# Convolution products inside the router, a product handed to the next body, and 32-row spreads of the router weights

**Trace summary.** One profiled execution on the slowest core, in us unless ns is written; L12 is line 12 of the kernel. 1 busy time (PEld: TensorE's weight loads), 2 busy tenths in 40 slices (PEclk: granted clock), 3 DMA queues, 4 the chain that ended last, 5 costly groups with the idle time before them and its releaser, 6 DMA issues.

```text
span 784.4 us, 17364 instructions
## 1 busy us (share of the span) xinstructions
PE 663.3 (85%) x7032; PEld 405.9 (52%) x7032; DVE 500.4 (64%) x1178; ACT 422.3 (54%) x761; POOL 242.9 (31%) x382
## 2 busy tenths in 40 slices
PE   0666797799889997899889997999889988994795
PEld 0444565465556565556556555656546555553342
DVE  6655346775678567866677576865777567355653
ACT  1233463665476656565566546566556547554442
POOL 1133433332350524243252325152343235122000
PEclk9985699899999999999999999999999999996698
DMA  6450205020501214120510232120511000100011
GB/s 180 89 127 1 45 6 126 1 41 6 120 11 43 44 37 96 42 45 3 130 29 15 46 78 53 42 46 7 125 42 29 18 7 2 42 2 1 15 28 41
DMA packets 6511, 36.48 MB, mean 47 GB/s; under 512 B 1248, under 2 KB 1824, under 8 KB 5536
## 3 DMA queue, kind: packets, MB, share of 16 engines
q1 hardware_dynamic: 5152, 28.96, 16.6%
q0 software_dynamic: 1280, 6.42, 3.5%
HBM read 21.19 MB, written 6.42 MB: 35 GB/s over the span
## 4 chain that ended last, share of the span: by engine, by line
PE 59%; DVE 16%; ACT 13%; issue 4%; POOL 4%; DMA 2%; SPq 0%; DVEq 0%; ACTq 0%; POOLq 0%
PE pz L1297 9%; PE py L1281 6%; PE pc L1281 5%; PE pt L1156 5%; PE pc L1110 4%; PE pc L1144 4%; PE pt L1071 4%; ACT split L565 4%; ACT hid L607 3%; PE pb L1207 2%; PE pc L1318 2%; ACT L607 2%; PE pt L1247 2%; PE pb L1318 2%; DVE ss L830 2%
## 5 line engine op out<-in xcount | busy, mean ns | idle before, releaser
L607 ACT ACTIVATE hid<-pz 128x392 f32<-128x392 f32 x256 | 122.7, 503 | 71.4 <-PE pz L1297 69.1
L1297 PE MATMUL pz<-split,w 128*128 128x392 f16 x512 | 129.7, 340 | 23.2 <-ACT hid L607 14.7
L457 POOL TENSOR_TENSOR split_tok<-xln,split_tok 98x512 f16<-98x512 f32 x64 | 78.3, 1249 | 125.1 <-ACT split_tok L556 125.1
L980 DVE TENSOR_TENSOR hg<-pb,hid 128x392 f32<-128x392 f32 x128 | 72.1, 564 | 41.2 <-PE pb L1318 25.0
L980 DVE TENSOR_TENSOR hg<-pc,hid 128x392 f32<-128x392 f32 x128 | 71.9, 561 | 36.0 <-ACT hid L607 23.7
L438 POOL TENSOR_TENSOR xp<-xf,xp 64x784 f16<-64x784 f32 x30 | 48.1, 1634 | 146.2 <-ACT xp L514 146.2
L1297 PEld LDWEIGHTS pz<-split,w 128*128 128x128 f16 x512 | 35.6, 99 | 86.6 <-ACT hid L607 53.0
L575 ACT ACTIVATE expk<-pt 98x512 f32<-98x512 f32 x64 | 37.4, 596 | 54.8 <-PE pt L1156 54.8
L450 POOL TENSOR_TENSOR res<-res,cg 128x392 f32<-128x392 f32 x32 | 31.5, 1016 | 110.5 <-DVE cg L920 110.5
L1281 PE MATMUL pc<-hg,all 128*64 128x392 f32 x256 | 56.7, 522 | 9.0 <-DVE hg L980 9.0
L835 DVE TENSOR_TENSOR xln<-xc,root 98x504 f32<-98x504 f32 x64 | 48.8, 798 | 18.9 <-POOL root L477 18.6
(11 more groups left out here) (213 smaller groups left out, 1236.8 us busy)
## 6 DMA issues: line engine op xcount, KB each, us to landing
xf<-in_x SPq DMA_DIRECT2D x14, 784.0 KB, 8.2
res<-in_x SPq DMA_DIRECT2D x16, 392.0 KB, 11.4
out_y<-t POOLq DMA_DIRECT2D x16, 392.0 KB, 4.3
xs<-xp SPq DMA_DIRECT2D x8, 420.5 KB, 3.9
xs<-xp SPq DMA_DIRECT2D x8, 413.2 KB, 5.4
zsh<-zt SPq DMA_DIRECT2D x72, 12.7 KB
all<-in_pack SPq DMA_DIRECT2D x1, 907.5 KB, 10.0
xf<-in_x SPq DMA_DIRECT2D x2, 448.0 KB, 6.1
```

The costliest lines, as they stand in the source:

```text
L457: g.tensor_tensor(split_tok[:, t, C:P], xln[:, t, :], split_tok[:, t, 0:C], ALU.subtract).then_inc(done, 1)
L607: s.activation(hid[j % 4][:], pz[j % 2][:, 0:CK], ACT.Gelu, scale=1.0 / (TS * WS)).then_inc(h_act, 1)
L980: v.tensor_tensor(hg[j % 4][:], pw[j % 2][:, 0:CK], hid[j % 4][:], ALU.mult).then_inc(hg_ready, 1)
L1297: last = mm(pz[h][:, 0:CK], w1_16[:, part, p, :], split2[m.par][:, o:o + CK], start=(part == 0), stop=(part == 1))
```

**Timings so far.**

- median of 3 runs: 786.51 us (785.83 to 787.56)
- profiled execution: 786.21 us, its span 784.4 us
- mean granted TensorE clock: 0.944
- TensorE busy (matmul): 663.3 us, 85%
- TensorE busy (weight load): 405.9 us, 52%
- VectorE busy: 500.4 us, 64%
- ScalarE busy: 422.3 us, 54%
- GpSimd busy: 242.9 us, 31%
- instructions: 17364, of them 7032 matmuls

**Task.**

```python
x = x + _L0_conv_ref(_gn(x), L0_conv_weight, ...)   # conv3x3(x, w) * sigmoid(conv3x3(relu(conv3x3(x, se_w1)), se_w2))
t = _to_tokens(x)                                   # 3136 tokens of 64 channels
t = t + _L1_attn_ref(_ln_t(t), ...)                 # linear attention: softmax of the keys over the tokens, 4 heads of 32
t = t + _L1_ffn_ref(_ln_t(t), ...)

def _moe(tokens, router_w, w1, b1, w2, b2):         # _L1_ffn_ref, 8 experts of 64 x 64
    logits = tokens @ router_w.T
    rw, re = jax.lax.top_k(softmax(logits), 2)
    rw = rw / rw.sum(-1)
    combine = zeros(N, E).at[arange(N)[:, None], re].set(rw)
    out = tokens
    for e in range(E):
        out = out + combine[:, e:e + 1] * (gelu(tokens @ w1[e] + b1[e]) @ w2[e] + b2[e])
    return out
```

**Patch.** Three things. The router is cut in four parts: after its first twelve steps VectorE makes cg of chunks 0 and 1, after four more cg of chunks 2 and 3, and the last two parts stand in the fourth expert stage. The last second product of chunk 3 (and its sum into t2) moves into the next body's first expert stage. The transposed router weights are laid out so that each half's chunk lies in a strip of 32 rows; a spread is one matmul of 32 rows and 392 columns, where it was four of 128 rows and 98 columns, and the expert bias likewise. With it the order in an expert stage is by pairs: both spreads of a pair are issued together. Some of ScalarE's and VectorE's steps in the fourth stage stand one or two j later.

```diff
+SR = 4 * E
...
+R_SECOND = 16
+R_SHARE = 18
...
+def pipeline_late(body):
+
+    for it in range(-1, B + 1):
+        body(image(it + 1), image(it), image(it - 1), image(it - 2))
...
-                hidden(m, 3, {1: when(c, lambda: ln_square(c.n * 2, 0, first)),
+                hidden(m, 3, {1: when(c, lambda: ln_square(c.n * 2, 0, [0])),
+                              2: when(c, lambda: ln_square(c.n * 2, 0, [1])),
                               4: when(c, lambda: ln_square(c.n * 2, 0, [2])),
                               5: when(c, lambda: ln_square(c.n * 2, 0, [3])),
-                              6: when(c, lambda: ln_high(c.n * 2, [0])),
-                              7: when(c, lambda: ln_high(c.n * 2, [1]))})
+                              7: when(c, lambda: ln_high(c.n * 2, [0]))})
+                if c is not None:
+                    ln_high(c.n * 2, [1])
...
-                prep(v.memset(b2_16[:], 0.0))
-                for q in range(NQ):
-                    rows = slice(q * 4 * E, (q + 1) * 4 * E)
-                    prep(v.tensor_copy(b2_16[rows, q, :], b2_32[rows, :]))
+                prep(v.tensor_copy(b2_16[:], b2_32))
...
 
-            def router(a):
+            m1, k1, m2, gap, r1, k2, r2 = (top[:, i, :] for i in range(7))
+            order = desc_sb.unsqueeze(1).to_broadcast([TL, NT, E])
+
+            def router_first(a):
 
                 step = Chain(dve, r_chain, a.n * R_CHAIN)
-                m1, k1, m2, gap, r1, k2, r2 = (top[:, i, :] for i in range(7))
                 flat = "p t e -> p (t e)"
-                order = desc_sb.unsqueeze(1).to_broadcast([TL, NT, E])
                 for h in range(2):
 
                     dve.wait_ge(r_mm, a.n * 2 + h + 1)
-                    t = slice(h * NT // 2, (h + 1) * NT // 2)
+                    low, full = (x[:].rearrange("p (j h) e -> p h j e", h=2)[:, h] for x in (lgl, lg))
                     ps = pt[h][0:TL, 0:NT // 2 * 2 * E].rearrange("p (t k) -> p t k", k=2 * E)
-                    step(v.tensor_copy(lgl[:, t, :], ps[:, :, E:2 * E]))
-                    step(v.tensor_tensor(lg[:, t, :], ps[:, :, 0:E], lgl[:, t, :], ALU.add))
+                    step(v.tensor_copy(low, ps[:, :, E:2 * E]))
+                    step(v.tensor_tensor(full, ps[:, :, 0:E], low, ALU.add))
                 step(v.tensor_reduce(m1, lg[:], AX.X, ALU.max))
                 step(v.tensor_tensor(oh1[:], lg[:], bc(m1, E), ALU.is_equal))
                 step(v.tensor_tensor(oh1[:], oh1[:], order, ALU.mult))
@@ -942,15 +951,29 @@
                                             in1=lg[:].rearrange(flat), op0=ALU.mult, op1=ALU.add))
                 step(v.tensor_reduce(m2, lg2[:], AX.X, ALU.max))
                 step(v.tensor_tensor(gap, m2, m1, ALU.subtract))
+
+            def router_second(a):
+
+                step = Chain(dve, r_chain, a.n * R_CHAIN)
+                step.k = R_GAP
                 step(v.tensor_tensor(oh2[:], lg2[:], bc(m2, E), ALU.is_equal))
                 step(v.tensor_tensor(oh2[:], oh2[:], order, ALU.mult))
                 step(v.tensor_reduce(k2, oh2[:], AX.X, ALU.max))
                 step(v.tensor_tensor(oh2[:], oh2[:], bc(k2, E), ALU.is_equal))
 
+            def router_share(a):
+
+                step = Chain(dve, r_chain, a.n * R_CHAIN)
+                step.k = R_SECOND
                 dve.wait_ge(r_weights, a.n * 2 + 2)
                 for oh, weight in ((oh1, r1), (oh2, r2)):
                     step(v.scalar_tensor_tensor(out=oh[:], in0=oh[:], scalar=CS, in1=bc(weight, E), op0=ALU.mult,
                                                 op1=ALU.mult))
+
+            def router_combine(a):
+
+                step = Chain(dve, r_chain, a.n * R_CHAIN)
+                step.k = R_SHARE
                 step(v.tensor_tensor(lg[:], oh1[:], oh2[:], ALU.add))
                 twice = [TL, NT, 2, E]
                 step(v.tensor_copy(comb[:, :, 0:4:2, :], lg[:].unsqueeze(2).to_broadcast(twice)))
@@ -979,12 +1002,13 @@
                     dve.wait_ge(b_mm, n + 1)
                     v.tensor_tensor(hg[j % 4][:], pw[j % 2][:, 0:CK], hid[j % 4][:], ALU.mult).then_inc(hg_ready, 1)
 
-            def body(c, a, m):
+            def body(c, a, m, left):
                 def when(image, step, *args):
 
                     return lambda: step(*args) if image is not None else None
 
-                between = {1: when(a, lambda: scale_rows(a, 2)), 2: when(a, lambda: scale_rows(a, 3))}
+                between = {1: when(a, lambda: scale_rows(a, 2)),
+                           2: lambda: (add_experts(left, NCK - 1), when(a, scale_rows, a, 3)())}
                 for i in range(NCK):
                     between[(3, 4, 6, 7)[i]] = when(a, key_range, a, range(2 * i, 2 * i + 2))
                 experts(m, 0, between)
@@ -1016,19 +1040,26 @@
                     split_planes(c, 0)
                     split_planes(c, 1)
                 if a is not None:
-                    router(a)
+                    router_first(a)
                 if c is not None:
                     L = c.n * 2
-                    for ck in range(NCK):
-                        gated(c, ck)
-
-                experts(m, 3, {1: when(c, lambda: (ln_sum(L, 0), ln_sum(L, 1), guess_root(c, 0))),
-                               4: when(c, scale_rows, c, 0),
-                               5: when(c, lambda: (scale_rows(c, 1), ln_sum(L, 2))),
-                               6: when(c, lambda: (ln_sum(L, 3), guess_root(c, 1)))})
-                add_experts(m, 3)
-
...
+                    gated(c, 0)
+                    gated(c, 1)
+                if a is not None:
+                    router_second(a)
+                if c is not None:
+                    gated(c, 2)
+                    gated(c, 3)
+                if c is None and a is not None:
+                    router_share(a)
+                    router_combine(a)
+                experts(m, 3, {1: when(a, router_share, a), 2: lambda: ln_sum(L, 0),
+                               3: lambda: (ln_sum(L, 1), guess_root(c, 0)), 4: when(a, router_combine, a),
+                               5: lambda: ln_sum(L, 2), 6: lambda: (scale_rows(c, 0), ln_sum(L, 3)),
+                               7: lambda: (scale_rows(c, 1), guess_root(c, 1))} if c is not None else {})
+
+            pipeline_late(body)
+            add_experts(image(B - 1), NCK - 1)
 
...
-                for n in range(2 * NCK):
-                    last = nc.tensor.transpose(dst[:, n * TL:(n + 1) * TL], flat[:, n * P:(n + 1) * P],
+                for n in range(NCK * NQ):
+                    rows = slice(n // (2 * NQ) * 2 * SR, (n // (2 * NQ) + 1) * 2 * SR)
+                    col = n % (2 * NQ) * TL
+                    last = nc.tensor.transpose(dst[rows, col:col + TL], flat[:, n * 2 * SR:(n + 1) * 2 * SR],
                                                ident16[0:TL, 0:TL])
                 last.then_inc(ct_t, 1)
+
+            def share_rows(ck, h):
+
+                g = ck // 2 * 2 + h
+                return slice(g * SR, (g + 1) * SR)
 
             def second(m, ck, p):
 
@@ -1271,10 +1309,10 @@
                         o = h * HALF + ck * CK
                         mm(out_y[h][:, 0:CK], tokid[:], split2[m.par][:, o:o + CK], start=True, stop=False,
                            skip_group_check=True)
-                    for q in range(NQ):
-                        for h in range(2):
-                            mm(out_y[h][:, q * TL:(q + 1) * TL], b2_16[:, q, :],
-                               combT[m.par][:, h, ck * TL:(ck + 1) * TL], start=False, stop=False, skip_group_check=True)
+                    for h in range(2):
+                        rows = share_rows(ck, h)
+                        mm(out_y[h][:, 0:CK], b2_16[rows, :], combT[m.par][rows, ck % 2, :], start=False, stop=False,
+                           skip_group_check=True)
 
                 pe.wait_ge(hg_ready, (m.n * NCK + ck) * 2 * NP + 2 * p + 2)
                 for h in range(2):
@@ -1290,44 +1328,51 @@
                 def first(j):
                     p, h = j // 2, j % 2
                     o = h * HALF + ck * CK
-                    if ck > 0 or j >= 2:
-
-                        pe.wait_ge(h_act, (m.n * NCK + ck) * 2 * NP + j - 1)
+                    wait(pe, h_act, (m.n * NCK + ck) * 2 * NP + j - 1)
                     for part in range(2):
                         last = mm(pz[h][:, 0:CK], w1_16[:, part, p, :], split2[m.par][:, o:o + CK],
                                   start=(part == 0), stop=(part == 1))
                     last.then_inc(h_mm, 1)
 
-                for j in range(2 * NP):
+                def spread(p):
+                    wait(pe, hg_ready, (m.n * NCK + ck) * 2 * NP + 2 * p)
+                    if ck == 0 and p == 0:
+
+                        pe.wait_ge(ct_done, m.n + 1)
+                    for h in range(2):
+                        rows = share_rows(ck, h)
```

(50 more changed lines are left out.)

**Estimate beforehand.** TensorE was taken to bound the kernel in steady state, busy 85% of the span. Spreads 9, router 10.5 and last product 8.5, less 1 us given back, summed to 27 us: 759.5 us, range 742 to 777.

**Effect.** Run time went up by 4.0%.

The changed kernel takes 818.9 us (816.76 to 821.04, 4 runs), the kernel before in the same comparison 787.03 us: a ratio of 1.0403, 95% interval 1.0375 to 1.0431. It is 32 us slower, where 759.5 us was forecast.

The account below looks back on a forecast made before the run.

Parts of the forecast that it names:

- a pair of spreads costs 0.17 instead of 0.34 us, 9 us in all: Expert stages: 32-row spreads share the array; 128 pairs give at most 22 us, 60% on the chain, chance 0.7: 9 us.
- the rival: VectorE sets the pace by the order by pairs, 0.1 us a pair: Expert stages: spreads wait for both hg, moved steps delay hg; 25 us lost outweigh 19, 792.5 us; chance of slower 0.07.
- the body's end gains 19 us: Router to body's end, 7 bodies: gated products inside the router save 10.5 us, the last product moved on 8.5 us.
- the 8.5 us put on the late product: Body's end: next body's matmuls fill the last product's wait for hg, about 1.2 us per body, times 7.
- 1 us given back: Fourth chunk: five moved router steps cost VectorE 2.2 us, most falling into its waits; 1 us taken off in all.
- the wait before the fourth chunk: TensorE's 1.21 us idle behind the router; two gated products inside the router let it centre tokens 1.5 us earlier.

**Why the prediction was wrong.**

**The main cause.** The change was forecast to bring 27 us and costs 32. What costs is the spreads (the matmuls that copy the router weights over 128 partitions): they became strips of 32 rows, and both spreads of a pair of experts are now issued together, behind both earlier hg (VectorE's products of router weights and hidden values). Put into the kernel before without anything else, with the router weights reaching other tokens and the same work, strips and order by pairs make it 827.8 us, 41 us slower. The order by pairs alone, with the old spreads, takes 815.24 us, where the kernel before takes 787.42 us. Strips alone, one at a time in the old order, take 815.1 us, and the same single matmuls of 392 columns over all 128 rows 784.86 us. So it is not the size of the matmul but the strip, and the order. In the change strips come in pairs, and there the order is the larger part: it costs 28 us alone, and the strips on top of it 12.6 us (no run has the order by pairs with 392 columns over all rows). In chunks 2 and 3 of a body the order alone adds 1.2 us, single strips 1.8 us, both 1.0 us, as the two of a pair share the array. In chunks 4 and 1 they add 2.3, 1.0 and, where the clock holds, 3.2 us; with both, it held in one steady body of six.

**Step "a pair of spreads costs 0.17 instead of 0.34 us, 9 us in all": the wrong step.** Strips and order, the change's whole edit to the spreads, cost 41 us where the sum has a gain of 9. The strips of a pair do share the array; both spreads start at the same 0.01 us. The forecast read that sharing from the convolution's 32-column matmuls, which stand in a long row of their own kind, and took no price for going in and out of the strip. A spread stands between products that use all 128 rows. Going from full rows to a strip keeps the next weight load from running under the matmul ahead: in the records of the weight loads it starts 0.01 us before its own matmul, where it starts 0.16 us before it with full rows. Going back to full rows with 128 columns of weights does the same. That is 0.10 us each way. For a shared pair it is 0.17 us saved and 0.20 us paid; one at a time it is 0.20 us for a spread ahead of 128 columns of weights, and 0.10 us for the 104 of 256 ahead of 64 columns. The section "The mechanism" of the page TensorE: Matmul & The Clock Gate, of the Trainium skill, says that a weight load is pulled ahead of matmuls in flight when its strip does not conflict with theirs, or into the background buffer. The trace agrees for strip beside strip, where the second of a pair starts with the first; between a strip and the full array it shows no load pulled ahead.

**Step "the rival: VectorE sets the pace by the order by pairs, 0.1 us a pair": named, but left out of the sum, priced too low and held unlikely.** It had 10 us on 96 pairs, and chances of 0.07 for slower. Alone the order costs 28 us. It adds 1.2 us to chunks 2 and 3 of a body (24.47 for 23.24), and 2.3 us to chunks 4 and 1 (30.46 for 28.20) where the clock holds, 3.9 us where it does not, in three of six steady bodies. In the fourth chunk the second hg of a pair stands behind the normalization's sums and the root's guess on VectorE (1.9 us), both spreads of the next pair wait for it (1.18 us), and in some bodies TensorE's granted clock falls to 1.2 GHz behind that wait (means of 0.65 and 0.78 in two stretches of 3 us of another body). Such a wait has to be priced with what the clock takes behind it: in the changed kernel a stretch at 1.2 GHz costs about 2.3 us, an estimate (seven groups take 5.3 us where their like take 3.0 us at 2.4 GHz), nearly as much as the waits of 2.8 us ahead of it. What ends last behind it decides: with router split and late last product alone two steady bodies of six ran a stretch at 1.2 GHz behind the waits (0.93 and 0.50 in two stretches of 3 us) and took 29.58 and 29.57 us for chunks 4 and 1, like the four that did not.

**Step "the body's end gains 19 us": right at its start, wrong in what it is worth.** TensorE does begin the fourth chunk 1.27 us earlier, 1.5 us were forecast. But router split and late last product alone, without strips, pair order or moved normalization, bring 2.7 us (785.57 beside 788.23 us), not 19, and a steady body takes 86.33 us with them and 86.23 without. Chunk 4 and the next chunk 1, which start 1.27 us earlier, take 29.58 us instead of 28.20: TensorE now waits 1.02 us for the shares to transpose and 1.60 us for an hg. VectorE has the last five router steps there now. The first wait is on the last of these; that they make the second one too is argued and has no run of its own. With strips and pair order in, the same two edits are worth more: they take 827.8 us to 814.3 us, and to 818.9 us with the normalization moved as well. The router part of a body is 1.27 us shorter there (8.28 for 9.56), and chunks 4 and 1 take 32.9 us on average both in the full change and in the kernel with strips and order alone. With the last product put back at the body's end the changed kernel takes 819.3 us against 818.9: the 8.5 us put on the late product came to nothing. TensorE's waits only change places: with the product at the end it waits 17.6 us for its hg, and moving it away raises the wait for the next image's normalized tokens from 20.4 to 37.3 us.

**Step "1 us given back": a term missing.** The sum priced the router's five steps and not the normalization steps, which the diff also puts one or two steps later. They feed the tokens that the next body turns first. With them later, beside router split and late product, TensorE waits 2.20 us before the first turn in a steady body, where it did not wait before, and that kernel is 3.5 us slower than the kernel before (790.91 beside 787.42 us); with them put back it is 2.7 us faster. In the full change putting them back gains 4.6 us (814.3 against 818.9 us), as the waits on hg grow from 14.3 to 25.0 us instead.

**What held.** Four matmuls of 98 columns and one of 392 take about the same 0.17 us (the kernel with the latter over all rows is 0.24% faster), the two strips of a pair share the array, and the wait before the fourth chunk goes.

**What to carry to other kernels.**

Before packing small matmuls into row strips, look at what stands on either side of them: a strip, or a pair of them, between full-array matmuls has its weight load, and that of the matmul behind it, exposed, and a matmul of the full rows with zeros costs the same columns and none of that. Joining two steps into one makes the first wait for the inputs of the second; price that at the stage where the engine that feeds them is busiest, not by the mean stage. And when a chain's start is moved earlier, add up what was moved into the stage behind it, every line of the diff: a gain lasts only if the wait that ends last there moves too.

**What was not expected of the hardware.**

- A weight load runs under the matmul ahead when both use all 128 rows and 128 columns (started 0.16 us ahead), and does not between 128 rows and a strip of 32, in either direction: 0.10 us each.
- The same 0.10 us is there before and after the change where the weights go from 128 columns to 64 or back, with all rows in use: a pair of first products takes 0.44 us on the chain behind a second product (64 columns) and 0.33 us behind a spread (128 columns), and a product with 64 columns starts 0.26 us behind a spread of 392 columns where one with 128 starts 0.17 us behind it.
- Two strips of 32 rows started in the same 0.01 us and wrote two PSUM tiles; the next matmul started 0.27 us behind them.
- Two waits of 1.16 and 1.64 us, with little work between them, were followed by a granted clock of 0.50 for the next 5 us, which by the estimate above cost 2.3 us more. In another kernel a stretch at 1.2 GHz behind waits of 1.02 and 1.60 us left the length of the body as it was (86.34 beside 86.33 us).
